# A decoder layer on one core: the last output norm a tile later, the passage between the two halves in another order, and 13 turns of the unit matrix at the start

### Which function is being tuned?

```python
# linear attention over chunks of 128, 16 heads of 32, with decay D; gate; RMS norm per head
q, k, v = silu(x @ Wq), silu(x @ Wk), silu(x @ Wv)
o = lightning_attn(q, k, v, log_decay)
o = group_rmsnorm(o * sigmoid(x @ Wg1 @ Wg2)) * norm_w
x = layernorm(x + o @ Wo)
# attention within the context, its weights applied to x
query, key = ctx @ Wq2.T + bq, ctx @ Wk2.T + bk
att = softmax(query @ key.T)
x = layernorm(x + x @ att.T)
# feed-forward, 512 -> 1536 -> 512, weights rounded to float8, a scale for each column
f = silu((x @ gate_w) * gate_s) * ((x @ up_w) * up_s)
x = layernorm(x + (f @ down_w) * down_s)
```

### What does the change do?

At the start TensorE turns the unit matrix 2, 2, 2 and 7 times after the four input turns of batch 0, into a bank that is not read. In the passage the list has another order; the scaling of the attention by the inverse of its sums goes from VectorE to ScalarE; the first three of four parts of the first two output products become a stage of their own (`out_part`), and `prep` 6 to 8 and the column norms take other places. The second of the two norms in `tail` comes after inner tile 1.

```diff
@@ -297,23 +297,24 @@
 
                 b, g = B - 1, G - 1
                 st = heads(b, None)
-                weights = st.index(("k", b, g)) + 1
-                ctx = st.index(("values", b, g - 1, 2))
-                return [("X", "first loads")] + st[:weights] + [("X", "loads"), ("X", "weights")] + st[weights:ctx] + [
-                    ("X", "ctx")] + st[ctx:] + [
-                    ("X", "qk"), ("scores", b, g), ("probs", b, g), ("state", b, g), ("prep", b, 5),
-                    ("X", "en", 0, 1), ("turned_back", b, g - 1), ("values", b, g, 0),
-                    ("values", b, g, 1), ("gate", b, g), ("X", "soft", 0, 1), ("ot", b, g - 1), ("values", b, g, 2),
-                    ("values", b, g, 3), ("X", "x1t", 0, 1), ("prep", b, 6), ("gated", b, g),
-                    ("X", "x1t_lo", 0, 1), ("norm_factors", b, g), ("X", "en", 2, 3), ("X", "soft", 2, 3),
-                    ("X", "x1t", 2, 3), ("X", "x1t_lo", 2, 3), ("prep", b, 7), ("turned_back", b, g), ("ot", b, g),
-                    ("X", "at", 0, 1), ("X", "at", 2, 3), ("prep", b, 8),
-                    ("out", b, 0), ("stats", b, 0), ("X", "squares", 0), ("X", "xm", 0),
+                weights = st.index(("k", b, g - 1)) + 1
+                loads = st.index(("k", b, g)) + 1
+                ctx = st.index(("values", b, g - 1, 1))
+                return [("X", "first loads")] + st[:weights] + [("X", "weights")] + st[weights:loads] + [
+                    ("X", "loads")] + st[loads:ctx] + [("X", "ctx")] + st[ctx:] + [
+                    ("scores", b, g), ("probs", b, g), ("X", "qk"), ("state", b, g), ("prep", b, 5),
+                    ("values", b, g, 0), ("values", b, g, 1), ("gate", b, g), ("X", "en", 0, 1),
+                    ("turned_back", b, g - 1), ("ot", b, g - 1), ("values", b, g, 2), ("values", b, g, 3),
+                    ("X", "soft", 0, 1), ("X", "x1t", 0, 1), ("gated", b, g),
+                    ("X", "x1t_lo", 0, 1), ("norm_factors", b, g), ("X", "en", 2, 3), ("out_part", b, 0),
+                    ("X", "soft", 2, 3), ("out_part", b, 1), ("X", "x1t", 2, 3), ("X", "x1t_lo", 2, 3),
+                    ("turned_back", b, g), ("ot", b, g),
+                    ("X", "at", 0, 1), ("X", "at", 2, 3), ("prep", b, 6),
+                    ("out", b, 0), ("stats", b, 0), ("prep", b, 7), ("X", "squares", 0), ("X", "xm", 0), ("prep", b, 8),
                     ("out", b, 1), ("stats", b, 1), ("norm", b, 0), ("X", "squares", 1), ("X", "xm", 1),
                     ("X", "squares", 2), ("X", "xm", 2), ("X", "squares", 3), ("X", "xm", 3),
-                    ("out", b, 2), ("stats", b, 2), ("norm", b, 1), ("X", "x2t", 0, 1),
-                    ("out", b, 3), ("X", "x2t", 2, 3), ("stats", b, 3), ("norm", b, 2), ("X", "norms"), ("norm", b, 3),
-                    ("X", "scales")]
+                    ("out", b, 2), ("stats", b, 2), ("norm", b, 1), ("X", "x2t", 0, 1), ("X", "norms"),
+                    ("out", b, 3), ("X", "x2t", 2, 3), ("X", "scales"), ("stats", b, 3), ("norm", b, 2), ("norm", b, 3)]
 
             def run(eng, stage, x_stage, inner_tile, down_tile, tail=None):
                 for st in first_batch_start():
@@ -402,7 +403,7 @@
             ct_turned, ct_done = sem("ct_turned"), sem("ct_done")
             x1_turned, x1t_done = sem("x1_turned"), sem("x1t_done")
             xp_ps, xp_done, xhi_done, exp_done = sem("xp_ps"), sem("xp_done"), sem("xhi_done"), sem("exp_done")
-            nmax_ready, einv_ready = sem("nmax_ready"), sem("einv_ready")
+            nmax_ready, att_done = sem("nmax_ready"), sem("att_done")
             mv2_ready, ve2_ready, rstd2_ready = sem("mv2_ready"), sem("ve2_ready"), sem("rstd2_ready")
             x2_ready, x2k_ready = sem("x2_ready"), sem("x2k_ready")
             g_ps, u_ps, th_done, tu_done, gu_done = sem("g_ps"), sem("u_ps"), sem("th_done"), sem("tu_done"), sem("gu_done")
@@ -414,6 +415,7 @@
 
             SQ = 2 * 3 * K
             SQ_ACT = 4
+            SQ_RAW = FT - 1
 
             def share(first, end, quarter):
                 return [first + (end - first) * (quarter + i) // 4 for i in range(2)]
@@ -510,12 +512,13 @@
                             inner_tile(i, f)
                         else:
                             down_tile(i, f - FT)
-                        if f == 0 and i > 0:
-                            tail(i - 1)
+                        if f < 2 and i > 0:
+                            tail(i - 1, f)
                         if i + 1 < B:
                             for st in X_STAGES[f]:
                                 x_stage(i + 1, st)
-                tail(B - 1)
+                tail(B - 1, 0)
+                tail(B - 1, 1)
 
 
             def sync_phase2(sp):
@@ -640,7 +643,9 @@
                     if t < C - 1:
                         rstd_op(mv3, ve3, rstd3, t, mv3_ready, ve3_ready, rstd3_ready, n)
 
-                def tail(i):
+                def tail(i, part):
+                    if part == 1:
+                        return
                     rstd_op(mv3, ve3, rstd3, C - 1, mv3_ready, ve3_ready, rstd3_ready, (i + 1) * C)
 
                 return x_stage, inner_tile, down_tile, tail
@@ -664,9 +669,9 @@
                                                  ACT.Copy, scale=(-1.0, 1.0)[i]).then_inc(xwh_done, 1)
                     elif st[0] == "squares":
                         act.wait_ge(og_done, 1 + B * G)
-                        act.wait_ge(prep_done, 1 + B * PREP)
                         for n in range(*share(SQ_ACT, SQ, st[1])):
                             dst, w = sq_piece(n)
+                            act.wait_ge(prep_done, 1 + (B - 1) * PREP + 6 if n < SQ_RAW else 1 + B * PREP)
                             nc.scalar.activation(dst, w, ACT.Square).then_inc(sq_act, 1)
                     elif st[0] == "ctx" and not first_x(b):
                         act.wait_ge(xp_ps, turned_free(b))
@@ -693,6 +698,11 @@
                             nc.scalar.activation(att[:, m, :], xp(b, en_use(m))[:], ACT.Exp, scale=-1.0,
                                                  bias=nmax[:, m:m + 1], accum_out=esum[:, m:m + 1]
                                                  ).then_inc(exp_done, 1)
+                    elif st[0] == "soft":
+                        for m in st[1:]:
+                            act.wait_ge(xp_done, xp_read(b, en_use(m)))
+                            nc.scalar.activation(att[:, m, :], att[:, m, :], ACT.Copy, scale=einv[:, m:m + 1]
+                                                 ).then_inc(att_done, 1)
                     elif st[0] == "at":
                         for m in st[1:]:
                             high(b, AT + m, att_hi[:, :, m * P:(m + 1) * P], blocks(b, AT + m), func=ACT.Copy)
@@ -765,7 +775,7 @@
                     if st[0] == "weights":
                         pe.wait_ge(xw_loaded, 32)
 
-                        pe.wait_ge(qkv_done, qkv_read(B - 1, pa_use("q", G - 1)))
+                        pe.wait_ge(qkv_done, qkv_read(B - 1, pa_use("q", G - 2)))
                         for i in range(2):
                             for k in range(KC):
                                 mm = nc.tensor.transpose(bank[0][:, (i * KC + k) * P:(i * KC + k + 1) * P],
@@ -804,7 +814,7 @@
                                   lambda k: qk_hi[:, 1, :], lambda k: qk_lo[:, 1, :], range(1)).then_inc(xp_ps, 1)
                     elif st[0] == "at":
                         for m in st[1:]:
-                            pe.wait_ge(xp_done, xp_read(b, en_use(m)))
+                            pe.wait_ge(att_done, C * b + m + 1)
                             turn(b, AT + m, lambda k: att[:, m, k * P:(k + 1) * P], range(K))
                     elif st[0] == "xm":
                         t = st[1]
@@ -965,10 +975,7 @@
                     elif st[0] == "soft":
                         for m in st[1:]:
                             dve.wait_ge(exp_done, b * C + m + 1)
-                            nc.vector.reciprocal(einv[:, m:m + 1], esum[:, m:m + 1]).then_inc(einv_ready, 1)
-                            dve.wait_ge(einv_ready, b * C + m + 1)
-                            nc.vector.tensor_scalar(att[:, m, :], att[:, m, :], einv[:, m:m + 1], None, ALU.mult
-                                                    ).then_inc(xp_done, 1)
+                            nc.vector.reciprocal(einv[:, m:m + 1], esum[:, m:m + 1]).then_inc(xp_done, 1)
                     elif st[0] == "at":
                         for m in st[1:]:
                             sl = (slice(None), slice(None), slice(m * P, (m + 1) * P))
@@ -1054,11 +1061,10 @@
                     if t >= 2:
                         norm3(i, t - 2)
 
-                def tail(i):
-                    if i < B - 1:
+                def tail(i, part):
+                    if part == 0 and i < B - 1:
                         stats3(i, C - 1)
-                    norm3(i, C - 2)
-                    norm3(i, C - 1)
+                    norm3(i, C - 2 + part)
 
```

(21 more changed lines are left out.)

### What does the profiler show before the change?

One profiled execution on the slowest core, in us unless ns is written; L12 is line 12 of the kernel. 1 busy time (PEld: TensorE's weight loads), 2 busy tenths in 40 slices (PEclk: granted clock), 3 DMA queues, 4 the chain that ended last, 5 costly groups with the idle time before them and its releaser, 6 DMA issues.

```text
span 649.5 us, 11871 instructions
## 1 busy us (share of the span) xinstructions
PE 620.2 (95%) x4436; PEld 392.8 (60%) x4436; DVE 436.9 (67%) x780; ACT 211.4 (33%) x422; POOL 332.2 (51%) x337
## 2 busy tenths in 40 slices
PE   5999999999999999859999999999999899999996
PEld 3876787768767786637845565445654455544444
DVE  4758866886778777797877854578544786445424
ACT  6343331343134303445434511236111453113310
POOL 3169674868576957676452242542334421335333
PEclk9999999999999999998989999999999999999999
DMA  6603302321223133512261240120511000000001
GB/s 211 178 18 99 98 34 98 112 81 48 97 78 116 34 112 80 167 50 33 99 120 27 34 97 2 65 33 0 97 32 48 16 0 1 0 32 33 0 1 65
DMA packets 65247, 41.33 MB, mean 64 GB/s; under 512 B 46272, under 2 KB 49088, under 8 KB 65216
## 3 DMA queue, kind: packets, MB, share of 16 engines
q1 hardware_dynamic: 64016, 40.40, 22.4%
q10 hardware_dynamic: 1200, 0.53, 0.3%
HBM read 32.53 MB, written 8.39 MB: 63 GB/s over the span
## 4 chain that ended last, share of the span: by engine, by line
PE 87%; DVE 8%; ACT 1%; issue 1%; POOL 1%; DMA 1%; POOLq 0%; DVEq 0%; ACTq 0%
PE bank L831 22%; PE bank L1375 15%; PE bank L845 13%; PE bank L746 10%; PE bank L1386 7%; PE bank L1455 6%; PE bank L1340 3%; PE bank L1411 3%; PE bank L1345 2%; PE bank L761 2%; PE bank L1395 1%; PE bank L1421 1%; PE bank L1361 1%; PE bank L1438 1%; DMA wdn<-in_L_attn_Wq_dram 1%
## 5 line engine op out<-in xcount | busy, mean ns | idle before, releaser
L831 PE MATMUL bank<-x2t_hi,wgu 128*128 128x512 f16 x384 | 146.7, 382 | 2.4 <-DVE fu L1007 2.4
L831 PE MATMUL bank<-x2t_lo,wgu 128*128 128x512 f16 x384 | 146.5, 382 | 0.0
L631 POOL TENSOR_TENSOR fu_lo<-fu,fu_hi 128x512 f16<-128x512 f32 x48 | 56.2, 1171 | 129.6 <-ACT fu_hi L706 129.4
L845 PE MATMUL bank<-wdn,fu_hi 128*128 128x512 bf16 (+1 forms) x204 | 73.5, 367 | 0.0
L845 PE MATMUL bank<-wdn,fu_lo 128*128 128x512 bf16 (+1 forms) x204 | 73.5, 367 | 0.0
L712 ACT ACTIVATE th<-bank,tanh_scale 128x512 f32<-128x512 f32 x48 | 32.9, 686 | 120.7 <-PE bank L831 120.5
L831 PEld LDWEIGHTS bank<-x2t_hi,wgu 128*128 128x128 f16 x384 | 37.7, 98 | 51.0 <-issue 5.3
L1218 POOL TENSOR_TENSOR rs<-ss_e,neg_half 128x16 f32<-128x16 f32 x16 | 48.5, 3032 | 34.6 <-DVE ss_e L1593 34.6
L831 PEld LDWEIGHTS bank<-x2t_lo,wgu 128*128 128x128 f16 x384 | 37.8, 98 | 43.1 <-issue 1.1
L1195 POOL TENSOR_TENSOR raw<-raw,magic 128x512 f32<-128x512 f32 x36 | 51.1, 1418 | 16.8 <-DVE magic L1536 16.8
L1002 DVE SCALAR_TENSOR_TENSOR tu<-th,bank 128x512 f32<-128x512 f32 x48 | 32.7, 681 | 25.4 <-ACT th L712 25.4
(11 more groups left out here) (197 smaller groups left out, 1408.5 us busy)
## 6 DMA issues: line engine op xcount, KB each, us to landing
xy<-in_x_dram SPq DMA_DIRECT2D x32, 256.0 KB, 4.2
x_scratch<-xy SPq DMA_DIRECT2D x16, 256.0 KB, 2.4
x1n<-x_scratch SPq DMA_DIRECT2D x16, 256.0 KB, 2.9
out_dram<-y SPq DMA_DIRECT2D x16, 256.0 KB, 2.0
raw<-in_L_ffn_gate_w_dram SPq DMA_DIRECT2D x12, 256.0 KB, 2.8
raw<-in_L_ffn_up_w_dram SPq DMA_DIRECT2D x12, 256.0 KB, 2.8
raw<-in_L_ffn_down_w_dram SPq DMA_DIRECT2D x12, 256.0 KB, 2.6
x1b<-x_scratch SPq DMA_DIRECT2D x48, 64.0 KB, 2.5
```

Of the source, the lines that this page charges most:

```text
L631: nc.gpsimd.tensor_tensor(fu_lo[:, f, :], fu[:, f % 2, :], fu_hi[:, f, :], ALU.subtract).then_inc(flo_done, 1)
L831: mm = nc.tensor.matmul(bank[first_bank + f % 2][:], wgu[:, w, k, f * P:(f + 1) * P], xt[:, k, :], start=(k + q == 0), stop=(k == K - 1 an ...
L845: mm = nc.tensor.matmul(bank[4 + t % 2 + h][:, cols], fa[:, f, t * P:(t + 1) * P], wdn[:, f, cols], start=(f + q == 0), stop=(f == FT - 1 ...
```

### How long did it take before?

| what | value |
| --- | --- |
| time, median of 3 runs | 651.21 us (651.06 to 651.35) |
| the profiled execution, its own time | 651.26 us |
| its span in the trace | 649.5 us |
| TensorE (PE) busy, matmuls | 620.2 us (95%) |
| VectorE (DVE) busy | 436.9 us (67%) |
| GpSimd (POOL) busy | 332.2 us (51%) |
| ScalarE (ACT) busy | 211.4 us (33%) |
| chain that ended last | PE 87%, DVE 8% |
| PE (products of inner tiles, L831) waiting for DVE's `fu` | 2.4 us in 3 waits, the longest 0.8 |

### Did it help?

About level: a run takes 0.24% less time than it did.

The changed kernel takes 649.14 us, before 651.04 us (medians of 22 runs each): a ratio of 0.9976, 95% interval 0.9965 to 0.9987. It is faster, by about 1.6 us. The runs of either kernel lie in two groups some 2 us apart, for a reason that the record does not show (10 and 12 runs of the changed kernel, at 646.6 to 647.6 and 649.1 to 650.4 us), so a median can move by that much, and the two profiled executions (651.26 us, from the upper group, and 647.48 us, from the lower) differ by 3.8 us. The traces are used here for single stretches, and medians for the whole.

A forecast was written before the change was run, and what follows sets the result against it. The prediction took TensorE to bound the kernel (busy 620.2 of 649.5 us). From 651.2 us it subtracted 2.0 (start), 5.5 (passage) and 2.4 (last output norm) to reach 641.3 us, range 637.0 to 646.5.

The forecast's parts named there:

- Turns at the start: Start, first 24 products: 13 turns fill pauses between input turns, the clock rises sooner; 2.0 of 2.93 us counted as saved.
- Late norm: Last output norm: its factor is ready a tile later, so TensorE's 0.8 us wait in each of three batches goes; 2.4 us.
- Passage: 270 to 324 us: VectorE relieved and output products moved into idle time, 9 us at most; 5.5 us counted as saved.
- The scalings cost nothing on ScalarE.: Passage: four attention scalings, about 0.5 us each, leave VectorE for ScalarE; no cost there was counted.
- About 4 us of output products move into idle time.: Passage: three quarters of the first two output products, about 4 us, move from TensorE-bound 300 to 324 us into idle time.
- VectorE is the limit, so less work there shortens the stretch.: Passage, 270 to 300 us: VectorE limits while TensorE idles; nearly 5 us of VectorE's work leaves the stretch.
- The postponed preparations only load VectorE later.: Passage: three preparations, about 0.9 us each, come back where VectorE is already busy 18.29 of 24 us.
- The prediction's rival: Passage: late preparations hold up ScalarE's squares, early column norms keep TensorE waiting some 11 us; 652.5 us; slower: chance 0.04.

### Why was the prediction wrong?

It forecast 641.3 us as the sum of three gains: 2.0 us from the turns at the start, 5.5 from the rebuilt passage and 2.4 from the late norm. The time is 649.14 us. The direction was right, and the main cause of the small gain is that the rebuilt passage costs 7 us instead of gaining 5.5. With the passage left as before, the turns and the late norm alone take 641.93 us; with the passage rebuilt alone the kernel takes 657.59 us, where before takes 651.06. The largest piece of this that one edit gives back is the scaling of the attention on ScalarE: with it alone back on VectorE the kernel takes 644.80 us. That 641.93 us without the passage lie so near the 641.3 forecast for all three is chance: those two gains came to 9.1 us, where 4.4 were forecast for them.

**Turns at the start: 2.0 us forecast, about 1.6 in the trace of the whole change and 2.1 with the passage left as before.** The mechanism was right: the first products start 0.23 instead of 0.43 us apart. They end 2.5 us sooner, and the gain shrinks because the next product waits for ScalarE.

**Late norm: 2.4 us forecast, 5.6 in the trace of the whole change and 6.2 with the passage left as before.** The mechanism was right and the size too small. I counted the three waits of 0.8 us of the inner tiles for VectorE's `fu`. In two batches a wait of 1.46 us of the context's product for `ct_lo`, also in the trace of before, went with it: it hung on the same delay of VectorE.

**Passage: "I count 5.5" saved, 7.2 lost on top of the other two. This step failed, in four ways.** The traces place 3.3 us of the loss in the passage and 2.5 in the batches behind it; the other 1.4 are not placed.

- *The scalings cost nothing on ScalarE.* I looked at the passage alone, but the edit holds for every batch. In the first batch two scalings of 0.66 us stand ahead of the tanh that VectorE needs, and TensorE waits 2.5 instead of 0.6 us for the low part of x. With the scaling back on VectorE alone the kernel takes 644.80 us: by the medians this is 4.3 of the 7.2 us, of which the traces place some 2.5.
- *About 4 us of output products move into idle time.* The first of them already lay in a wait. Moving both parts alone, in the old order, left the time at 642.02 us: the second product fell from 2.9 to 0.85 us, and the 12 products behind the emptied stretch ran at half pace (5.4 instead of 3.1 us). The prediction saw that the clock falls to 0.66 between 290 and 300 us, but not that the fall can move to the next products.
- *VectorE is the limit, so less work there shortens the stretch.* Its load fell by 5 us in 20, but the chain through softmax and normalisation kept its length: counted from the k product the first product of x with the attention starts after 37.25 us, before after 37.15. Part of what was freed went to the lower clock: with TensorE's waits filled with turns of the unit matrix it starts after 35.8 us.
- *The postponed preparations only load VectorE later.* They also bring GpSimd three times 2.6 us in a stretch where it makes squares and roots: in the whole change the chain runs on GpSimd from 300.4 to 318.3 us, and the first inner tile comes 2.1 us later behind the first product of x with the attention. With the scaling on VectorE, the column norms last and the waits filled, the chain still ran there on GpSimd from 299 to 317 us (644.44 us); with the preparations put back as well it ran on TensorE, and the kernel took 641.96.

The last three, the place of the column norms and the earlier turns of the context's weights, which was not tested alone, make up the rest. They cannot be added up one by one: filling the waits alone gave no gain clear of noise, putting the preparations back (on top of the scaling) cost 2.1 us, and putting them back with the waits filled gained 2.5 us. Even with all of this put right the passage came out only 1.35 us shorter than the old one, a quarter of the 5.5. And each time the clock was held in the passage by filled waits it fell at a later place: behind the column norms, or, with these last, in the first inner tiles, where 64 products took 16.7 us, 15.7 with the preparations back too, and 14.0 in the whole change. Why it falls there in some kernels and not in others stays open.

The prediction's rival, preparations that hold up the squares and TensorE with them, names part of this, but its 11 us were far too many: the longest wait of TensorE for a square was 0.75 us.

### What carries over to other kernels?

Before moving work from a busy engine to an idle one, look at every place where the edit acts, and at what stands behind it in the other engine's queue. Filling an idle gap with useful products empties the place where they stood, and what counts is how the engine's clock looks there, and behind it, afterwards. Where several engines are nearly even, an order that is changed in six places at once should be measured place by place.

### What did the runs show of the hardware?

- The granted clock falls to 0.50 (the 1.2 GHz level) after stretches in which TensorE mostly waits, and the products behind them run at half pace: in the whole change, after 294 to 298 us with 1.23 and 0.77 us busy of each 2, 12 products took 5.3 instead of 3.1 us. Turns of the unit matrix in the waits kept it at 1.00. The Trainium skill (TensorE: Matmul & The Clock Gate, "HAM oscillation — how this bites in real kernels") tells of such waits from DMA; here they come from VectorE.
- In seven of the ten kernels profiled the granted clock fell during or right after the 96 one-column products of the column norms, and the 12 products behind them took 4.4 to 5.5 us. In before and in three others of the seven TensorE's rows read as fully busy there, without a wait. In the three other kernels, the whole change among them, the clock stayed at 1.00 and the 12 products took 2.75 to 3.0 us, so these products alone do not decide it.
- The same scaling of 128x512 took 0.49 us on VectorE and 0.66 us on ScalarE in the batches behind the passage.
